# Four transformer layers: a new order and a fourth key and value bank in the third attention, halved steps in the fourth

### What is the reference?

```python
# third attention: per token, heads against heads
cq = h_t @ Wc + bc
q = concat([(cq @ Wcq + bcq).reshape(b, s, 16, 16), _rope((cq @ Wqr + bqr).reshape(b, s, 16, 8))], -1)
ckv = h_t @ Wckv + bckv
k = concat([(ckv @ Wck + bck).reshape(b, s, 16, 16), _rope((h_t @ Wkr + bkr).reshape(b, s, 16, 8))], -1)
v = (ckv @ Wv + bv).reshape(b, s, 16, 16)
scores = jnp.einsum('bsid,bsjd->bsij', q, k) * SCALER
attn = jax.nn.softmax(scores, axis=-1)
out = jnp.einsum('bsij,bsjd->bsid', attn, v).reshape(b, s, 256) @ Wo + bo
# third feed-forward: ternary weights, sigmoid(x @ w1.T) * (x @ w2.T), then @ w3.T
# fourth attention: 32 heads of 8, 8 key and value heads, softmax over 256 tokens
k = jnp.repeat(k, 4, axis=2)
v = jnp.repeat(v, 4, axis=2)
scores = jnp.einsum('bqhd,bkhd->bhqk', q, k) * scale
out = jnp.einsum('bhqk,bkhd->bqhd', jax.nn.softmax(scores, axis=-1), v)
# fourth feed-forward: weights looked up in a table of 16, silu(gate) * up, then down
# after each block
x = _layernorm(x + block(x))
```

### What was edited?

- In a2 keys and values have four homes: banks 2, 3, 6 and 2 again. The projection of tile 2 waits for nothing of that kind, the one of tile 3 for the value products of tile 0.
- The scores of a tile are three steps (`first_scores`, `other_scores`, `rope_scores`), the sums of values two (`first_values`, `other_values`), and a2 has a new order. One restated list orders a2 together with the end of f1 and the beginning of f2.
- The fillers before the turns 7 and 8, in a2's `latents` and in a2's `values` are gone (7 + 26 + 7 + 11 matmuls).
- In a3 every transposed score matmul and every exponential is tracked by half (`PARTS = 2`): 64 exponentials of 128x512 for 32 of 128x1024, and each of the two score matmuls waits only for its own half of the bank pair.
- The splitting of f3's first weights, four pieces, is done by GpSimd alone, in a3's `beside` steps.
- The layer norm adds, measures and inverts by tile, and its readers, the turn and the store, wait by tile.

```diff
 class Norm: add_and_measure
-        if factor is None:
-            dve.tensor_tensor(self.z[:, par], sublayer_out, x_res, ALU.add).then_inc(self.z_ready, 1)
...
+        for t in range(TILES):
+            if factor is None:
+                dve.tensor_tensor(self.z[:, par, t], sublayer_out[:, t], x_res[:, t], ALU.add).then_inc(self.z_ready, 1)
...
+        for t in range(TILES):
+            dve.wait_ge(self.z_ready, TILES * n + t + 1)
             dve.bn_stats(self.stats[:, par, t], self.z[:, par, t]).then_inc(self.measured, 1)
+            dve.wait_ge(self.measured, 2 * TILES * n + 2 * t + 1)
+            dve.bn_aggr(self.mean_var[:, par, t], self.stats[:, par, t]).then_inc(self.measured, 1)
 def invert_root(self, pool, n):
-        pool.tensor_tensor(rstd, self.mean_var[:, par, :, 1], self.eps, ALU.add).then_inc(self.var_eps_ready, 1)
-        pool.tensor_tensor(rstd, rstd, self.minus_half, ALU.pow).then_inc(self.rstd_ready, 1)
+        for t in range(TILES):
+            rstd = self.rstd[:, par, t]
+            pool.wait_ge(self.measured, 2 * TILES * n + 2 * (t + 1))
+            pool.tensor_tensor(rstd, self.mean_var[:, par, t, 1:2], self.eps[:, 0:1], ALU.add).then_inc(self.var_eps_ready, 1)
+            pool.wait_ge(self.var_eps_ready, TILES * n + t + 1)
+            pool.tensor_tensor(rstd, rstd, self.minus_half[:, 0:1], ALU.pow).then_inc(self.rstd_ready, 1)
 def store(self, sp, n, target, stored):
-        sp.dma_start(target, self.x_all[:, n % SEQS]).then_inc(stored, 16)
+        for t in range(TILES):
+            sp.wait_ge(self.y_ready, TILES * n + t + 1)
+            sp.dma_start(target[:, t], self.x_all[:, n % SEQS, t]).then_inc(stored, 16)
 class Turned:
-    PAUSES = {3: 8, 4: 8, 7: 7, 8: 26, 10: 4, 11: 7}
+    PAUSES = {3: 8, 4: 8,  10: 4, 11: 7}
 def turn(self, pe, n, bank):
-        self.norm.wait_y(pe, n)
-        for c in range(DC):
-            for t in range(TILES):
+        for t in range(TILES):
+            pe.wait_ge(self.norm.y_ready, TILES * n + t + 1)
+            for c in range(DC):
                 last = pe.transpose(...)

+class SplitWeightsBeside(SplitWeights):
+    def round_hi(self, pool, i):
+        pool.wait_ge(self.loaded[i % self.RING], 16 * (i // self.RING + 1))
+        pool.tensor_copy(self.pieces[i][1], self.raw_of(i)).then_inc(self.hi_done, 1)
+    def rest_lo(self, pool, i):
+        pool.wait_ge(self.hi_done, i + 1)
+        pool.tensor_tensor(self.pieces[i][2], self.raw_of(i), f32(self.pieces[i][1]), ALU.subtract).then_inc(self.lo_done, 1)
...
+    def gpsimd(self, pool, slot, slots):
+        for i in self.due(slot, slots):
+            self.round_hi(pool, i)
+            self.rest_lo(pool, i)

 heads_stage (a1 and a3)
+    PARTS = 2 if SHARED_KEYS else 1
 def scoresT(p):
-            if p < PAIRS_ALONE:
-                wait(pe, probs_ready, 1, p, 0)
-            else:
-                pe.wait_ge(probs_ready, p - 1)
+            before = p - 1 if p < PAIRS_ALONE else p - 2
...
                 for t in range(TILES):
-                    last = pe.matmul(home[:, t]..., start=True, stop=not causal, skip_group_check=True)
+                    wait(pe, probs_ready, TILES, before, t + 1)
+                    pe.matmul(home[:, t]..., start=True, stop=True, skip_group_check=True).then_inc(scoresT_ready, 1)
+                return
 def exponentials(p):
-            act.wait_ge(scoresT_ready, p + 1)
...
-            nc.scalar.activation(probs[:, p % PROB_PAIRS], home_T(p)[:, :, 0:WIDTH], ACT.Exp, scale=scale).then_inc(probs_ready, 1)
+            for part in range(PARTS):
+                act.wait_ge(scoresT_ready, PARTS * p + part + 1)
+                of = slice(part, part + 1) if PARTS == 2 else slice(0, 2)
+                nc.scalar.activation(probs[:, p % PROB_PAIRS, of], home_T(p)[:, of, 0:WIDTH], ACT.Exp, scale=scale).then_inc(probs_ready, 1)

 token_stage (a2)
-    pX, pA, pB, pS = (bank(0), bank(6)), bank(1), (bank(2), bank(3)), (bank(4), bank(5))
+    pX, pA, pB, pS = (bank(0), bank(6)), bank(1), (bank(2), bank(3), bank(6), bank(2)), (bank(4), bank(5))
 def latents(s):
-            if s == 1:
-                take(4)
-                fill_pause(pe, consts, pS[0], 7)
 def project(n):
-            if n >= 2:
-                pe.wait_ge(value_made, 2 * (n - 1))
-            else:
+            if n < 2:
                 take(2 + n)
+            if n == NT - 1:
+                pe.wait_ge(value_made, 2)
-            pe.matmul(pB[n % 2], ...
+            pe.matmul(pB[n], ...
+        def plain(n, k):
+            pe.wait_ge(score_made, 2 * n + k + 1)
+            for d in range(CHUNK) if k == 0 else range(CHUNK - PAIRED):
+                if k == 1 and d == CHUNK - 2 * PAIRED:
+                    pe.wait_ge(paired, n + 1)
+                last = pe.matmul(pS[n % 2][:, 0:WIDTH], consts["ident"], score_prod[:, (2 * n + k) % SCORE_RING, d], start=k == 0 and d == 0,
+                                 stop=False, skip_group_check=True)
+            last.then_inc(score_used, 1)
-        def scores(n):
+        def first_scores(n):
...
+            plain(n, 0)
+        def other_scores(n):
+            plain(n, 1)
+        def rope_scores(n):
             pe.wait_ge(rope_ready, n + 1)
...
+        def turned_values(n, k):
+            s, t = divmod(n, TILES)
+            pe.wait_ge(value_made, 2 * n + k + 1)
+            for j in range(CHUNK):
+                for c in range(DC):
+                    last = pe.matmul(pO[:, c, t * P:(t + 1) * P], value_prod[:, k, j, c * P:(c + 1) * P],
+                                     consts["ident"], is_transpose=True, ...)
+            last.then_inc(value_used, 1)
-        def values(n):
+        def first_values(n):
             if n == 0:
                 take(7)
-                fill_pause(pe, consts, pO.rearrange("p c q -> p (c q)"), 11)
...
+            turned_values(n, 0)
+        def other_values(n):
+            turned_values(n, 1)

 build
-        f3_split = SplitWeights(nc, a3_mem, "f3_split", f3_pieces, ...)
+        f3_split = SplitWeightsBeside(nc, a3_mem, "f3_split", f3_pieces, ...)
+def restate(order, named, text):   # replaces a run of the order by the same steps in the order of the text
+        restate(order, named, """
+            f1 hidden 14, f1 halves 13, f1 down 12, a2 set_up 0, f1 beside 13, a2 turn_x 0, f1 hidden 15, f1 halves 14, f1 down 13,
+            recycle cleared 0, a2 x_split 0, f1 halves 15, f1 down 14, a2 latents 0, f1 down 15, a2 project 0, a2 project 1, f1 measure 1,
+            a2 rotate 0, f1 normalise 1, a2 first_products 0, a2 turn_x 1, f1 beside 14, a2 bias_residual 0, a2 other_products 0, a2 first_scores 0,
+            a2 rotate 1, a2 some 0, a2 x_split 1, f1 beside 15, a2 first_products 1, a2 latents 1, a2 other_scores 0, a2 rope_scores 0, a2 prepare 0,
+            a2 other_products 1, a2 shift 0, a2 exp 0, a2 project 2, a2 some 1, a2 weigh 0, a2 rotate 2, a2 first_scores 1, a2 first_weighted 0,
+            a2 first_products 2, a2 other_weighted 0, a2 other_scores 1, a2 other_products 2, a2 shift 1, a2 rope_scores 1, a2 first_scores 2,
+            a2 some 2, a2 exp 1, a2 weigh 1, a2 project 3, a2 first_values 0, a2 bias_residual 1, a2 other_values 0, a2 rotate 3, a2 other_scores 2,
+            a2 first_weighted 1, a2 first_values 1, a2 other_values 1, a2 other_weighted 1, a2 rope_scores 2, a2 out 0, a2 first_products 3,
+            a2 gather 0, a2 other_products 3, a2 prepare 1, a2 first_scores 3, a2 other_scores 3, a2 shift 2, a2 exp 2, a2 some 3, a2 weigh 2,
+            a2 prepare 2, a2 measure 0, a2 rope_scores 3, a2 first_weighted 2, a2 shift 3, a2 normalise 0, a2 exp 3, a2 other_weighted 2,
+            a2 prepare 3, f2 turn_x 0, a2 weigh 3, a2 first_values 2, a2 first_weighted 3, a2 other_values 2, f2 x_split 0, a2 other_weighted 3,
+            a2 first_values 3, f2 hidden 0, a2 other_values 3, f2 beside 0, a2 gather 1, f2 hidden 1, f2 halves 0, a2 measure 1, f2 beside 1,
+            a2 out 1, f2 hidden 2, f2 beside 2, f2 halves 1, f2 down 0, f2 beside 3, f2 hidden 3, f2 halves 2, f2 beside 4, f2 down 1, f2 turn_x 1,
+            a2 normalise 1, f2 hidden 4, f2 halves 3, f2 down 2""")
```

More of the change, by code:

```diff
@@ L160, in bring, with key @@
     order[at:at] = taken
+def restate(order, named, text):
+    def key(word):
+        parts = [int(part) if part.isdigit() else None if part == "None" else part for part in word.split("/")]
+        return parts[0] if len(parts) == 1 else tuple(parts)
+    steps = []
+    for entry in text.replace("\n", " ").split(","):
+        stage, step, k = entry.split()
+        steps.append((named[stage], step, key(k)))
+    at = min(order.index(step) for step in steps)
+    assert len(steps) == len(set(steps)) and set(order[at:at + len(steps)]) == set(steps)
+    order[at:at + len(steps)] = steps
 def perform(nc, stages, order):
@@ L995, in ffn_stage @@
         leaves[X_BANKS[b]] = (turned.lo, first - SEQS + b + 1)
-        leaves[D_BANKS[b]] = (norm.z_ready, first + b + 1)
```

(59 more changed lines are left out.)

45 lines of the change are left out of this document (21 added, 24 removed).

### What did one profiled run look like?

The page is one execution under the profiler, slowest core; times in us unless marked ns, Lnnn a source line. Parts: engine busy times, 40 slices in busy tenths (PEclk is TensorE's granted clock), DMA queues, the critical chain, the costliest instruction groups (busy, mean ns, idle before and its releaser), DMA issues.

```text
span 562.4 us, 9258 instructions; the slowest of 8 cores (556.3 to 562.4 us)
## 1 busy us (share of the span) xinstructions
PE 485.8 (86%) x3517; PEld 410.8 (73%) x3517; DVE 418.6 (74%) x742; ACT 282.6 (50%) x486; POOL 122.7 (22%) x118
## 2 busy tenths in 40 slices
PE   4889999988999988798877789997998788998894
PEld 3779999888878986566677668786887544555793
DVE  3586888898648779999668787898767867664643
ACT  3464456464646766698558420111143476766531
POOL 0120100493302053210200286093005200000001
PEclk9799999999999999899989989998999999999998
DMA  8665532000001220222012200011010101100001
GB/s 207 211 165 189 164 106 54 2 26 26 2 0 41 82 76 26 57 95 63 2 40 99 70 1 26 1 55 28 2 29 20 50 26 34 50 0 1 2 1 38
DMA packets 12907, 30.47 MB, mean 54 GB/s; under 512 B 2240, under 2 KB 4672, under 8 KB 12480
## 3 DMA queue, kind: packets, MB, share of 16 engines
q1 hardware_dynamic: 10704, 25.19, 15.0%
q10 hardware_dynamic: 2160, 4.69, 2.7%
HBM read 27.16 MB, written 2.72 MB: 53 GB/s over the span
## 4 chain that ended last, share of the span: by engine, by line
PE 49%; DVE 28%; ACT 10%; issue 9%; DMA 2%; POOL 1%; DVEq 0%; POOLq 0%; SPq 0%; ACTq 0%
PE banks L893 7%; PE banks L2425 4%; PE banks L2394 4%; PE banks L911 3%; DVE all_lut_buffers L606 3%; PE banks L2372 3%; PE banks L1498 3%; PE banks L1885 3%; ACT a_probs L1583 3%; PE banks L2306 2%; PE banks L1470 2%; PE banks L1446 2%; PE banks L1419 2%; DVE all_shared L2007 2%; DVE all_x_all L752 2%
## 5 line engine op out<-in xcount | busy, mean ns | idle before, releaser
L1583 ACT ACTIVATE a_probs<-banks 128x1024 f32<-128x1024 f32 (+1 forms) x48 | 45.8, 956 | 16.5 <-PE banks L1470 12.7
L741 POOL TENSOR_TENSOR all_rstd<-all_mean_var,all_eps 128x2 f32<-128x2 f32 x16 | 3.1, 195 | 231.2 <-DVE all_mean_var L731 226.3
L566 ACT ACTIVATE all_lut_buffers<-all_lut_low,all_lut_bases,all_lut_steps 128x688 f32<-128x688 bf16 (+1 forms) x56 | 50.0, 897 | 6.2 <-DVE all_lut_buffers L606 6.2
L1666 DVE TENSOR_REDUCE a_q_pad<-banks 128x4 f32<-128x1024 f32 x32 | 38.6, 1222 | 12.8 <-PE banks L1446 12.8
L606 DVE COPY_PREDICATED all_lut_buffers<-all_lut_bit,all_lut_buffers 128x688 f32<-128x688 uint8 (+1 forms) x49 | 46.4, 950 | 0.5
L893 PE MATMUL banks<-all_xT,f_act 128*128 128x256 f32 (+2 forms) x280 | 44.3, 289 | 2.8 <-DVE all_xT L799 2.8
L893 PE MATMUL banks<-all_xT,f_mul 128*128 128x256 f32 (+2 forms) x280 | 42.7, 283 | 0.0
L893 PEld LDWEIGHTS banks<-all_xT,f_act 128*128 128x128 f32 (+2 forms) x280 | 37.2, 187 | 4.0 <-DVE all_xT L799 3.7
L911 PE MATMUL banks<-f_down,f_h 128*128 128x256 f32 (+2 forms) x184 | 30.4, 293 | 10.6 <-DVE f_h L969 10.6
L1446 PE MATMUL banks<-a_kT,a_qT 128*128 128x512 f32 x96 | 35.4, 439 | 4.1 <-DVE a_q_pad L1664 2.8
L893 PEld LDWEIGHTS banks<-all_xT,f_mul 128*128 128x128 f32 (+2 forms) x280 | 37.3, 186 | 0.0
(11 more groups left out here) (225 smaller groups left out, 1218.8 us busy)
## 6 DMA issues: line engine op xcount, KB each, us to landing
all_shared<-in_a_q SPq DMA_DIRECT2D x4, 512.0 KB, 11.5
a__26112_54<-in_a_out SPq DMA_DIRECT2D x3, 512.0 KB, 13.1
all_shared<-in_f_act SPq DMA_DIRECT2D x1, 1024.0 KB, 7.9
all_shared<-in_f_mul SPq DMA_DIRECT2D x1, 1024.0 KB, 10.5
all_shared<-in_f_down SPq DMA_DIRECT2D x1, 1024.0 KB, 12.5
a__26112_54<-in_f_act SPq DMA_DIRECT2D x2, 512.0 KB, 6.7
a__26112_54<-in_f_mul SPq DMA_DIRECT2D x2, 512.0 KB, 7.0
a__26112_54<-in_f_down SPq DMA_DIRECT2D x2, 512.0 KB, 5.0
```

Source lines behind the costliest of these rows:

```text
L566: self.nc.scalar.activation(self.leaf(c, v)[:, 0:n], self.low[:, c % 2, 0:n], ACT.Identity, scale=self.steps[:, v:v + 1], bias=self.bases[ ...
L1583: nc.scalar.activation(probs[:, p % PROB_PAIRS], home_T(p)[:, :, 0:WIDTH], ACT.Exp, scale=scale).then_inc(probs_ready, 1)
L1666: dve.tensor_reduce(to, pS[p % 2][:].rearrange("p t (j q) -> p t j q", j=2), AX.X, ALU.max, negate=True).then_inc(max_ready, 1)
```

### What were the times without the change?

| | before |
|---|---|
| median of 3 runs | 563.78 us (563.18 to 563.92) |
| the profiled execution | 564.22 us |
| span of its slowest core | 562.4 us (cores 556.3 to 562.4) |
| TensorE matmuls, busy | 485.8 us (86%) |
| VectorE busy | 418.6 us (74%) |
| ScalarE busy | 282.6 us (50%) |
| GpSimd busy | 122.7 us (22%) |
| chain that ended last | PE 49%, DVE 28%, ACT 10%, issue 9% |

### Did it help?

Faster: a run takes 2.4% less time than it did.

The changed kernel takes 0.9759 of the time before (95% interval 0.9735 to 0.9782): 549.6 to 550.5 us where the kernel before takes 563.2 to 563.9. Runs in which one die of the chip ran at a lower clock are left out of all ratios here; in some that are left in, of the kernel before too, two cores still ran at a lower clock, which widens the intervals of the experiments, so these are best compared by their medians and by stretches.

The account below looks back on a forecast made before the run. The prediction took VectorE as the third attention's limit and, in the fourth, score transposes waiting for whole exponentials. Gains of 4.5 + 3 + 0.5 = 8.0 us gave 555.8 us, between 549 and 562.5.

Parts of the forecast that it names:

- project 2 no longer waits, so tile 2 and tile 0 fill each other's gaps: Third attention, wait for tile 1's scores: a fourth bank lets tile 2's products and tile 0's weighting fill it.
- VectorE is the limit and its work the floor; 4.5 of 6.9 idle us: Third attention: VectorE's work bounds it; of 6.9 us idle in two windows, 4.5 us would be gained.
- the 26 fillers go, and the transposes start when their data is there: Third attention, second window: 26 filler matmuls, 7.86 us on the chain, go; transposes behind them start once data is there.
- The step on the other side: Without fillers TensorE's clock drops; added ScalarE work and slower GpSimd splits hold up the fourth attention: 568 us; slower 0.09.
- halves gain 3 us: Fourth attention: one score matmul runs under the other half's exponential; 5.0 us of 30 idle on TensorE, 3 us gained.
- the price on ScalarE: Fourth attention: two instructions of 595 ns replace one of 956, about 0.23 us a pair, 7.5 us over 32 pairs.
- The 0.5 us for the norms by tile and the split: Norms by tile allow earlier transposes, and splitting last weights on GpSimd frees VectorE and ScalarE; together 0.5 us.

### Why was the prediction right in the end, and where its steps missed?

The forecast was 555.8 us (549 to 562.5), a gain of 8; the gain was 13.6 us (0.9759 of 563.8 is 550.2 us), in the range and near its fast end.

**The main cause.** The third attention's stretch (from its first step on VectorE to that of the next stage, median of 8 cores) went from 80.8 to 70.4 us, by a free bank for the keys and values of tile 2, the order that uses it, and fillers that this order no longer needs. With tile 2 back in the bank of tile 0 (the free bank went to tile 3), and three steps moved as that demands, the stretch was 77.8 us: 7.4 of the 10.4 us. With the fillers put back into the changed kernel it was 79.1 us. With its scores and values in whole steps it was 71.9, and the next stage 2.3 us longer. These three add up to more than the gain, since each takes away what the others rest on; they are no shares of a sum. The free bank was not tried in the old order, so what it is worth without the new order is not shown.

**The step "project 2 no longer waits, so tile 2 and tile 0 fill each other's gaps"** was right. The wait of 4.5 us ahead of the maximum of tile 1's scores is gone (0.0 us in the changed kernel), and with tile 2 back in the bank of tile 0 VectorE is idle 14.6 us of the stretch against 7.5.

**The step "VectorE is the limit and its work the floor; 4.5 of 6.9 idle us"** is the one that failed. It held less than half of the size, 4.5 against 10.4 us, and the floor was no floor. VectorE's idle time in the stretch fell by 3.7 us (11.2 to 7.5), near the 4.5; the rest is its busy time, which fell by 6.5 us with the same work (69.4 to 62.9), as fewer of its steps with two SBUF inputs stood behind GpSimd. Nor did this busy time set the pace: with GpSimd's products cut short in the kernel before, it fell by 9 us, but the stretch by 2 only, and the kernel took 1.0006 of its time (0.9978 to 1.0034), because VectorE then waited longer for TensorE's sums (9.8 us for 4.5 on one core). TensorE and VectorE hand work to each other all through the stage, and TensorE, its fillers counted, was itself busy 75 of 82 us on a core of the kernel before. What shortened the stage was work of both that could run side by side.

**The step "the 26 fillers go, and the transposes start when their data is there"** was right only together with the new order. All four groups of fillers taken out alone made the kernel before slower, 1.0065 of its time, with the granted clock of the stage at 0.84 instead of 0.95 (medians; each is a mean of time at 2.4 and at 1.2 GHz): the fillers' 14.4 us were saved, but TensorE was idle for 10.6 us more, its other matmuls took 6.3 us longer, and the fourth attention 1.5 us longer. Put back into the new order the fillers cost 8.7 us: 15.3 us of them stand on the chain, while the other matmuls got only 3.6 us faster and the idle time 2.8 us shorter. Here filler matmuls paid while TensorE would have waited in their place (17.5 us idle without them), and cost more than they gave once it waited less (8.5 us).

**The step on the other side** named a lower clock without fillers. That mechanism showed in the old order, as said. In the new one the stage's clock was 0.92 against 0.95 in the kernel before (medians), and the stage is 10.4 us shorter all the same.

**The fourth attention.** The step "halves gain 3 us" met its sum: 92.6 to 89.3 us. Its parts were off. Taking the halves alone out of the changed kernel made the stretch 6.2 us longer, 95.5 us. And the price on ScalarE was overstated, 7.5 us over 32 pairs. The 956 ns it started from is a mean over two sizes: the whole exponentials of the fourth attention, 128x1024, take 1026 ns, and 128x768 ones of the second attention 814. The two halves of a pair also overlap: 599 ns each, they take 1.09 us together, so that ScalarE was busy 34.7 us with the halves where it had been 32.7, 2.0 us more.

The changed kernel with whole exponentials is 2.9 us slower there than the kernel before. By estimate some 1.5 us of it come with a drop of the granted clock (0.83 in a window of 10 us) that all its cores show and seven of eight of the kernel before do not: where the kernel before showed the same drop, with its fillers out, its stretch was 1.5 us longer. At the stage's opening the first exponential starts 0.7 to 1.2 us later (23.8 to 24.2 us into the stage for 23.0 to 23.1 before, on seven cores each). Putting the split of the last weights back on the other two engines made this start 0.5 us earlier in the changed kernel with its halves, but changed its stretch by 0.2 us only. It was not tried together with whole exponentials, and what brings the drop of the clock about stays open.

**The 0.5 us for the norms by tile and the split.** The split is worth nothing that shows (89.1 and 89.3 us). The norms were not tested apart. The stretch behind the fourth attention, which the rest of the change hardly touches, is 0.6 us shorter, and on every core (38.2 to 38.3 us for 38.8 to 38.9), but that is an argument and no proof; the stretch ahead of the third attention differs less between the kernels (0.8 us) than between the cores of one (3 us).

### What carries over to other kernels?

An engine that is 85% busy in a stage need not be its limit: look at what ends its waits, and ask what the stage would do if its busy time fell. Two engines that hand tiles to each other can gain much from one more buffer that lets the next tile start, with an order of both queues that uses it; try taking out the filler work after that, as here it still paid before. An experiment that removes one part from the new kernel prices it given the rest, so several such prices may exceed the whole gain.

### What did the runs show of the hardware?

- A VectorE step with two SBUF inputs (128x512) takes 0.69 us alone and, in the case shown, 2.77 us beside a GpSimd step, ending 0.55 us after it; products that read a bank are not touched (2.28 us).
- Fillers of 128x512 take 0.25 us each on the chain at a granted clock of 1.00 (2.74 us for 11) and 0.45 us at 0.54 (3.17 us for 7).
- Two exponentials of 128x512 in a row (599 ns each) take 1.09 us, as they overlap. Over one of 128x1024 (1026 ns) they add 0.06 us a pair to ScalarE's busy time (34.7 us for 32.7 over 32 pairs), where 0.17 would be added without the overlap.
- The same 336 matmuls of a stage took 59.9 us at a mean granted clock of 0.95 and 66.2 us at 0.84.
